# Query projection of six of eight groups by Strassen's seven block products, in a decoder layer kernel

### Which function is being tuned?

```python
# x: (1024, 512) after the first residual; H = 32 heads, KVH = 8, D = 128
xn = layernorm(x)
q = (xn @ Wq)          # Wq: 512 x 4096
k, v = ctx @ Wk, ctx @ Wv
q, k = rope(q), rope(k)              # q * cos + rotate_half(q) * sin
attn = softmax(masked(q @ k.T / sqrt(D)))    # 4 query heads share one K, V
x = x + concat(attn @ v) @ Wo        # Wo: 4096 x 512
```

### Which lines change?

For groups 2 to 7 the two head pairs, the two halves of the inner dimension and the two token halves form a 2 x 2 by 2 x 2 block product, which Strassen's scheme (in Winograd's form) computes with seven block products of 12 matmuls in place of eight. The four sums of token blocks are made once, the four sums of weight blocks in every group. Products 6, 7 and 4 accumulate in one pair of banks, from which ScalarE copies the running sum after 6 and after 7; VectorE adds the copies (or that of product 1) to other products. K goes to DRAM, so that k_rot's rows hold sums, weight parts and a second query array. The diff, cut to its core:

```diff
+    k_dram = nc.dram_tensor("k_scratch", (KV_HEADS, P, TOK), F32, kind="Internal").ap()
...
+        q_rot = (q_mem[:, :].rearrange("p (b h q) -> p b h q", b=UB, h=GROUP),
+                 k_rot[:, 1:3, :].rearrange("p a (b h q) -> p (a b) h q", h=GROUP, q=S))
...
+        X_OF = {1: x_part(0, 0), 2: x_part(1, 0), 3: x_part(1, 1),
+                4: (pair(k_split[:, 3, :]), pair(k_split[:, 4, :])),
+                5: x_part(0, 1),
+                6: (pair(late[:, 2 * BANK:4 * BANK]), pair(late[:, 4 * BANK:6 * BANK])),
+                7: (pair(late[:, 6 * BANK:8 * BANK]), pair(late[:, 8 * BANK:10 * BANK]))}
+        W_OF = {1: w_part(0, 0), 2: w_part(0, 1), 3: w_extra(5), 4: w_part(1, 1), 5: w_part(1, 0), 6: w_extra(6), 7: w_extra(7)}
...
+        RAW_OF = {1: A11_RAW, 2: A12_RAW, 4: A22_RAW, 7: A11_RAW, 5: A21_RAW, 6: A22_RAW, 3: A12_RAW}
+        X4_F32, X5_F32 = pair(k_rot[:, 4, :]), pair(k_rot[:, 3, :])
+        X6_F32, X7_F32 = pair(late_f32[:, 4 * BANK:6 * BANK]), pair(late_f32[:, 8 * BANK:10 * BANK])
+        FIRST_FAST = 2
...
+            def keep_k(p, done):
+                sp.wait_ge(rotated, QK_K + 4 * p + 4)
+                sp.dma_start(k_dram[2 * p:2 * p + 2].rearrange("g p k -> p g k"), k_rot[:, 2 * p:2 * p + 2, :]).then_inc(done, 16)
...
-                sp.dma_start(k_now, k_rot[:, bass.ds(g, 1), :].rearrange("p o k -> p (o k)")).then_inc(d_k, 16)
+                sp.dma_start(k_now, k_dram[bass.ds(g, 1)].rearrange("o p k -> (o p) k")).then_inc(d_k, 16)
...
+            def multiply(i, j, dst, first=True, last=True):
+                (w_hi, w_lo), (x_hi, x_lo) = W_OF[i], X_OF[i]
+                col = slice(j * P, (j + 1) * P)
+                for c in range(2):
+                    m = mm3(dst[:, :], (w_hi[:, c, col], w_lo[:, c, col]), (x_hi[:, c, :], x_lo[:, c, :]),
+                            first and c == 0, last and c == 1, goes_on=not (first and last))
+                m.then_inc(FILLED[i][0], 1)
+            def weights_of(i, g):
+                wait_ready(pe, i, g)
+                if i in X_PLACE:
+                    pe.wait_ge(x_ready, X_PLACE[i])
+            def m2(u, g):
+                weights_of(2, g)
+                for j in range(2):
+                    pe.wait_ge(s_turned, 2 * u + j + 1)
+                    multiply(2, j, SC[j])
+            def odd_unit(g):
+                u = 2 * g + 1
+                pe.wait_ge(c11_added, fast_count(g + 1, 1))
+                pe.wait_ge(x_added, ADDED_1 + UTILES * (u - 2) + 3)
+                scores(u, 1)
+                times_v(g, u - 1, 0, tiles_out=4)
+                weights_of(6, g + 1)
+                for j in range(2):
+                    pe.wait_ge(m1_kept, fast_count(g + 1, j))
+                    multiply(6, j, RING[2 + j], first=False, last=False)
+                weights_of(7, g + 1)
+                for j in range(2):
+                    pe.wait_ge(u_kept, u_count(6, g + 1, j))
+                    multiply(7, j, RING[2 + j], first=False, last=False)
+                weights_of(4, g + 1)
+                for j in range(2):
+                    pe.wait_ge(u_kept, u_count(7, g + 1, j))
+                    multiply(4, j, RING[2 + j], first=False)
+                pe.wait_ge(wo_split, GROUP * (g + 1))
+                project_out(u - 1, 0, RING[0])
+                pe.wait_ge(qk_dve, QK_Q + GROUP * (u + 1) + 3)
+                project_out(u - 1, 1, RING[2])
+                pe.wait_ge(qk_dve, QK_Q + GROUP * (u + 1) + 4)
+                project_out(u - 1, 2, RING[3])
+                project_out(u - 1, 3, RING[1])
+            def even_unit(g, last=False):
+                u = 2 * g + 2
+                scores(u, 0)
+                times_v(g, u - 1, 1, tiles_out=3)
+                weights_of(5, g + 1)
+                for j in range(2):
+                    pe.wait_ge(x_added, ADDED_1 + UTILES * (u - 2) + (4 if j else 1))
+                    multiply(5, j, RING[j], last=False)
+                if not last:
+                    weights_of(1, g + 2)
+                    pe.wait_ge(o_lo, 4 * u - 2)
+                    for j in range(2):
+                        multiply(1, j, RING[2 + j], last=False)
+                weights_of(3, g + 1)
+                for j in range(2):
+                    pe.wait_ge(t1_added, t1_count(5, g + 1, j))
+                    multiply(3, j, RING[j], first=False)
+                if not last:
+                    m2(u, g + 2)
+                pe.wait_ge(t1_added, t1_count(3, g + 1, 0))
+                project_out(u - 1, 0, RING[0])
+                for j in range(2):
+                    if last:
+                        pe.wait_ge(s_turned, 2 * u + j + 1)
+                    else:
+                        pe.wait_ge(c11_added, fast_count(g + 2, j))
+                    project_out(u - 1, 1 + j, SC[j])
+                pe.wait_ge(t1_added, t1_count(3, g + 1, 1))
+                project_out(u - 1, 3, RING[1])
             unit(1, 1, 0, new_wq=CH, first=True)
             pe.wait_ge(d_k, 16)
-            unit(2, 0, 0)
-            with pe.Fori(1, KV_HEADS - 1) as g:
-                unit(2 * g + 1, 1, g, new_wq=CH * (g + 1))
+            scores(2, 0)
+            times_v(0, 1, 1)
+            for h in range(GROUP):
+                next_q(2, 0, h)
+            output_tile(0, 1, 1, 0)
+            output_tile(0, 1, 1, 1)
+            weights_of(1, FIRST_FAST)
+            for j in range(2):
+                pe.wait_ge(qk_dve, QK_Q + GROUP * 3 + 3 + j)
+                multiply(1, j, RING[2 + j], last=False)
+            m2(2, FIRST_FAST)
+            for i in range(2, UTILES):
+                pe.wait_ge(x_added, ADDED_1 + UTILES + i - 1)
+                project_out(1, i, RING[i - 2])
+            with pe.Fori(1, KV_HEADS - 2) as g:
+                odd_unit(g)
                 pe.wait_ge(d_k, 16 * (g + 1))
-                unit(2 * g + 2, 0, g)
+                even_unit(g)
+            odd_unit(KV_HEADS - 2)
+            pe.wait_ge(d_k, 16 * (KV_HEADS - 1))
+            even_unit(KV_HEADS - 2, last=True)
...
+            def round_weight(i, g):
+                if i in (1, 2, 4):
...
+                copy(W_OF[i][0], RAW_OF[i]).then_inc(w_rounded, 1)
...
+            def round_x(i, src, done, n):
+                act.wait_ge(done, n)
+                copy(X_OF[i][0], src).then_inc(x_rounded, 1)
+            def keep(i, g, j, dst, done):
+                wait_filled(act, i, g, j)
+                copy(dst, by_batch(RING[2 + j][:, :])).then_inc(done, 1)
...
+            def swap_sum(u, h, src, done, n):
+                use = (QK_Q + GROUP * u, h)
+                b = use_parity(use)
+                act.wait_ge(done, n)
+                act.wait_ge(rotated, use[0] + use[1] - 1)
+                copy(by_batch(swapped[0:HALF, b, :]), src[HALF:P])
+                copy(by_batch(swapped[HALF:P, b, :]), src[0:HALF]).then_inc(qk_act, 1)
...
+            def odd_unit(g, last=False):
+                swap_c11(g + 1, 0)
+                swap_c11(g + 1, 1)
+                round_wo_head(g, 0)
                 output_hi(2 * g, 0)
-                round_wo(g)
-                unit(2 * g + 1, 1)
+                keep_u2(g + 1, 0)
+                round_wo_head(g, 1)
+                keep_u2(g + 1, 1)
+                round_wo_head(g, 2)
+                keep_u3(g + 1, 0)
+                round_wo_head(g, 3)
+                keep_u3(g + 1, 1)
+                move_max(2 * g + 1)
+                swap_c21(g + 1, 0)
+                exponentials(2 * g + 1)
+                swap_c21(g + 1, 1)
+                move_sum(2 * g + 1)
+                if not last:
+                    for i in (1, 2, 4):
+                        round_weight(i, g + 2)
+            def even_unit(g, last=False):
                 output_hi(2 * g + 1, 1)
-                unit(2 * g + 2, 0)
+                swap_c22(g + 1, 0)
+                swap_c22(g + 1, 1)
+                if not last:
+                    keep_m1(g + 2, 0)
+                    keep_m1(g + 2, 1)
+                    round_weight(7, g + 2)
+                    round_weight(6, g + 2)
+                move_max(2 * g + 2)
+                exponentials(2 * g + 2)
+                swap_c12(g + 1, 0)
+                swap_c12(g + 1, 1)
+                move_sum(2 * g + 2)
+                if not last:
+                    for i in (5, 3):
+                        round_weight(i, g + 2)
+            round_wq(1)
+            output_hi(0, 0)
+            round_wo(0)
+            unit(1, 1)
+            output_hi(1, 1)
+            unit(2, 0)
+            for i in (1, 2, 4):
+                round_weight(i, FIRST_FAST)
+            round_x(7, X7_F32, x_summed, 3)
+            round_x(6, X6_F32, x_summed, 4)
+            act.wait_ge(qk_filled, QK_Q + 2 * GROUP * FIRST_FAST)
+            round_x(5, X5_F32, x_summed, 2)
+            round_weight(7, FIRST_FAST)
+            round_weight(6, FIRST_FAST)
+            keep_m1(FIRST_FAST, 0)
+            keep_m1(FIRST_FAST, 1)
```

(317 more changed lines are left out.)

34 lines of the change are left out of this document (26 added, 8 removed).

### What does the profiler show before the change?

How to read it: one execution, slowest core, us unless ns; L and a number is a source line. 1 busy time by engine, 2 the same in 40 slices (tenths; PEclk the granted TensorE clock), 3 DMA queues, 4 the chain that set the end, 5 groups by cost and what they waited for, 6 DMA issues and landing times.

```text
span 584.5 us, 9016 instructions
## 1 busy us (share of the span) xinstructions
PE 567.1 (97%) x2978; PEld 462.6 (79%) x2978; DVE 446.3 (76%) x765; ACT 260.6 (45%) x545; POOL 257.6 (44%) x206
## 2 busy tenths in 40 slices
PE   5999899999999999999999999999999999999996
PEld 4987789888777787877878787787878777787784
DVE  4688685867978687777778777777877788689965
ACT  4352343444576264443725444362554346244503
POOL 0163424225357247517534761753376075336023
PEclk9899999999999999999999999999999999999998
DMA  8770404060223110230202013020202302010003
GB/s 296 260 191 19 127 1 137 7 163 5 105 62 121 52 57 36 73 109 0 108 24 84 36 72 108 0 108 6 102 36 72 108 0 108 0 36 0 1 2 144
DMA packets 28940, 43.41 MB, mean 74 GB/s; under 512 B 5812, under 2 KB 14260, under 8 KB 28920
## 3 DMA queue, kind: packets, MB, share of 16 engines
q1 hardware_dynamic: 28920, 43.15, 22.3%
HBM read 33.18 MB, written 6.29 MB: 68 GB/s over the span
## 4 chain that ended last, share of the span: by engine, by line
PE 83%; DVE 9%; issue 2%; ACT 2%; POOL 2%; DMA 1%; SPq 0%; DVEq 0%; POOLq 0%; ACTq 0%
PE bank L458 24%; PE bank L460 23%; PE bank L459 23%; PE bank L673 4%; PE bank L656 4%; DVE rope_tmp L1059 2%; PE bank L464 2%; PE bank L743 1%; DVE late L1059 1%; ACT rope_tmp L799 1%; DMA raw<-in_ctx 1%; POOL rope_tmp L1600 1%; POOL wide_lo L1540 1%; DVE mid_lo L1059 1%; PE bank L494 1%
## 5 line engine op out<-in xcount | busy, mean ns | idle before, releaser
L1600 POOL TENSOR_TENSOR rope_tmp<-rope_tmp,sinT 128x512 f32<-128x512 f32 x64 | 82.8, 1294 | 160.7 <-ACT rope_tmp L799 160.7
L799 ACT ACTIVATE rope_tmp<-bank 64x512 f32<-64x512 f32 x160 | 95.0, 594 | 94.4 <-PE bank L460 55.0
L458 PE MATMUL bank<-wide_hi,mid_hi 128*128 128x512 f32 x320 | 125.1, 391 | 0.2 <-DVE mid_lo L1059 0.2
L459 PE MATMUL bank<-wide_lo,mid_hi 128*128 128x512 f32 x320 | 124.6, 389 | 0.0
L460 PE MATMUL bank<-wide_hi,mid_lo 128*128 128x512 f32 x320 | 124.6, 389 | 0.0
L458 PE MATMUL bank<-xnT_hi,wide_hi 128*128 128x512 f32 x256 | 101.6, 397 | 0.2 <-POOL wide_lo L1540 0.2
L460 PE MATMUL bank<-xnT_hi,wide_lo 128*128 128x512 f32 x256 | 99.8, 390 | 0.0
L459 PE MATMUL bank<-xnT_lo,wide_hi 128*128 128x512 f32 x256 | 99.8, 390 | 0.0
L1540 POOL TENSOR_TENSOR wide_lo<-raw,wide_hi 128x512 fp32r<-128x512 f32 x64 | 84.1, 1347 | 31.8 <-ACT wide_hi L799 31.8
L1059 DVE TENSOR_TENSOR rope_tmp<-bank,cosT 128x512 f32<-128x512 f32 x80 | 54.5, 682 | 33.6 <-ACT rope_tmp L799 33.3
L799 ACT ACTIVATE mid_hi<-bank 128x512 fp32r<-128x512 f32 x64 | 33.1, 603 | 99.7 <-PE bank L673 99.7
(11 more groups left out here) (123 smaller groups left out, 840.6 us busy)
## 6 DMA issues: line engine op xcount, KB each, us to landing
raw<-in_L_xattn_Wq SPq DMA_DIRECT2D x8, 1024.0 KB, 7.2
raw<-in_L_xattn_Wo SPq DMA_DIRECT2D x16, 512.0 KB, 3.9
v_now<-v_scratch SPq DMA_DIRECT2D x8, 512.0 KB, 3.3
v_scratch<-turned SPq DMA_DIRECT2D x14, 256.0 KB, 2.4
k_rot<-k_rot SPq DMA_DIRECT2D x7, 512.0 KB, 2.9
raw<-in_ctx SPq DMA_DIRECT2D x8, 256.0 KB, 5.2
q_mem<-in_L_xattn_Wv SPq DMA_DIRECT2D x4, 512.0 KB, 5.2
q_mem<-in_L_xattn_Wk SPq DMA_DIRECT2D x4, 512.0 KB, 6.3
```

Source lines behind the costliest of these rows:

```text
L458: pe.matmul(dst, lhs[0], rhs[0], start=first, stop=False)
L459: pe.matmul(dst, lhs[0], rhs[1], start=False, stop=False)
L799: return act.activation(dst, src, ACT.Copy)
L1600: pool.tensor_tensor(swapped[:, b, :], swapped[:, b, :], sinT[:, t * UTOK:(t + 1) * UTOK], ALU.mult).then_inc(rope_sin, 1)
```

### How long did it take before?

| | |
|---|---|
| median of three runs | 583.15 us (582.96 to 584.77) |
| profiled execution: its own time, its span | 586.26 us, 584.5 us |
| TensorE (PE) busy | 567.1 us (97%) |
| VectorE (DVE) busy | 446.3 us (76%) |
| ScalarE (ACT) busy | 260.6 us (45%) |
| GpSimd (POOL) busy | 257.6 us (44%) |
| mean granted TensorE clock | 0.994 of full |
| chain that ended last | PE 83%, DVE 9% |
| cosine product from PSUM, DVE, mean | 682 ns |
| copy of a weight's high part, ACT, 320 to 385 us, mean | 636 ns |

### Faster or slower?

Run time went up by 7.4%.

The changed kernel takes 627.37 us (median of four runs, 626.02 to 628.41) against 583.96 us for the kernel before on the same chip: 1.0742 times, with a 95% interval of 1.0709 to 1.0775. The forecast was 577 us, within 567 to 591.

The account below looks back on a forecast made before the run. TensorE was taken as the bound in the groups: 583 us, less 16 for removed matmuls, plus 7 for the start and 3 for small waits, gave 577 us, range 567 to 591.

Parts of the forecast that it names:

- TensorE as the bound, and the size of its saving: Groups' stretch: TensorE is busy throughout and sets the end; 72 matmuls fewer at 0.22 us save 16 us.
- Room on the other engines: Groups in the loop: VectorE at 45.5 us and GpSimd at 38 us still fit a group of 48.5 us.
- small waits: Handing on of rotary halves between VectorE, ScalarE and GpSimd: 0.5 us a group lost, 3 us in all.
- The strongest way to the other side: Groups: VectorE, waiting over 3 us a group, becomes the bound; no gain, start's cost left, about 590 us; slower overall 0.34.
- The start: Units 2 and 3: GpSimd's 22 us of token and 15 us of weight passes make TensorE wait some 7 us, once.

### Why was the prediction wrong?

The main cause: the seven products take 16 us of matmuls from TensorE, but the work that they add on VectorE and GpSimd stands in chains that TensorE waits for. Three pieces of it were left out together: the sums of token blocks, GpSimd's sums of weight blocks and low parts of four weight blocks from group 3 on, and VectorE's sums of a bank and a kept copy. The kernel then took 589.3 us in place of 627.4, that is 1.0072 for 1.0742 times the kernel before; some 39 of the 43 us went with them, though it was still no faster than before. Left out alone, the token sums gave back about 17 us, VectorE's sums about 18 us and GpSimd's work from group 3 on about 9 us (differences of the ratios, times the 585 us of the kernel before beside these runs); their sum is 5 us more than the three gave back together.

- **TensorE as the bound, and the size of its saving.** Right. 72 matmuls fewer ran, at a pitch of 0.23 us. With the three pieces of work left out a group took 49.57 us against 51.59 before, 2.0 of the 2.7 us that twelve matmuls are worth.
- **Room on the other engines.** This step failed. VectorE was priced at 45.5 us of a 48.5 us group, and only "small waits" of 0.5 us a group were set against it. The price was good: VectorE was busy 46.7 us a group (186.94 us in four), although the cosine products added 3.4 us where about 2 us had been taken. But the price was summed over both units of a group, and all six added sums lie in the second, even one, where VectorE's work stands in one chain of 25 us between TensorE's scores and the next unit's. The even unit took 29.1 us where its matmuls need 25.8, and the odd unit 24.8 for 23.1: 5 us a group, not 0.5. With the added sums alone left out a group fell from 53.9 to 50.5 us. The strongest way to the other side, VectorE with waits of more than 3 us a group becoming the bound, had named this; its 590 us were too low, as they took 7 us for the start, which lost 23 us, and groups hardly longer than the 51.6 us of before, where they took 53.9 us.
- **The start.** GpSimd's passes over tokens and weights were expected to make TensorE wait 7 us once, around units 2 and 3 and ahead of product 6. The engine was right, the size and the place were not: units 1 to 3 lost 23 us, 16.5 us of it in waits and most of the rest in slower matmuls. The estimate set 37 us of passes against 26 us of TensorE's work, which would be 11 us rather than 7, and did not count the 11.1 us for which GpSimd was busy in unit 2 already before the change. Two joins of token blocks stood ahead of the low parts that unit 1 needs (its wait grew from 0.23 to 3.48 us), in unit 2 TensorE waited 8.6 us for the low part of product 1, and in unit 3 three waits came to 4.5 us. With the token sums alone left out the kernel took 611.1 us; the wait in unit 1 was 0.28 us and that in unit 2 still 4.55 us.
- **The last even unit.** Missing in the sum. It has no products 1 and 2 of a next group, so TensorE has only 20 us of work there, but VectorE's chain is as long as in any even unit: TensorE waited 7.2 us at its end. The 24 matmuls that lengthened unit 2 were not won back here. The wait was still 6.7 us with all three pieces of work left out.
- **The clock.** Missing in the sum. Behind a wait of 3.1 us the granted clock of the odd unit was 0.93 and its scores took 3.07 us, in place of 1.95; the odd unit took 24.8 us. Where the wait was 1.4 us the odd unit took 23.2 us, with scores of 1.95 us. So such a wait on TensorE cost about half as much again in slower matmuls, at the lower of its two levels, 1.2 in place of 2.4 GHz, for part of the unit: the granted clock was 0.64 of full from 357.32 to 362 us and full from there to 382 us. Over the whole kernel TensorE was busy as long as before, 567 us, with 16 us of matmuls fewer. The Trainium skill, "TensorE: Matmul & The Clock Gate", section "HAM oscillation — how this bites in real kernels", tells of a kernel in which every wait makes the work behind it start at the lower clock. The traces here agree for four of the five waits of 3.0 to 3.1 us between groups.

What stays open: with the three pieces of work left out, unit 2 still took 7.7 us more than its matmuls need, 4.6 us of it in a wait for the low part of product 1. How much of that is GpSimd's order and how much the weights of the first group was not tried, and neither were other banks for the output tiles of the even unit or a shorter chain in the last even unit.

### What carries over to other kernels?

Where work is taken from the bounding engine and given to others, add up the others' work for each stretch between two hand-overs, not as a mean over the period: here a forecast of 45.5 of 48.5 us hid an even unit in which VectorE alone, from the first hand-over to the last, took 25 us, and the unit took 29 us. Count a one-time preparation by what stands behind it in the same in-order engine, and look at the last round, where the pipeline no longer has the next round's work to fill it. A wait of the matrix engine may be paid twice, once as idle time and once as slower matmuls.

### What did the runs show of the hardware?

VectorE's operations with two on-chip inputs varied widely: in the changed kernel the rotary sums, all of one size, took from 0.63 to 2.80 us. What GpSimd does beside them is one cause. With GpSimd's work on weights cut from group 3 on, the products of q_mem and the cosines had a mean of 0.84 us, with GpSimd busy 106.8 us in four groups, where it had been 1.70 us, with GpSimd busy 144.6 us, while sums with one input in PSUM stayed at 0.69 us in both. The rotary sums kept a mean of about 1.1 us. The Trainium skill, "GPSIMD Engine Reference", section "Specifications", says that GpSimd shares its on-chip memory interfaces with VectorE and contends with VectorE's operations that have two on-chip inputs; the numbers of the cosine products agree.

The waits of 3.0 to 3.1 us between groups did not always bring the lower clock: behind four of the five the odd unit took 24.8 us, behind one of them 23.2 us. Of the waits of 2.0 to 2.15 us, with GpSimd's work from group 3 on cut, the first was followed by an odd unit of 24.8 us and the other four by 23.2 us.
